# Two-layer compressed interaction network: the early loads reordered, and two pairs of round 0 multiplied in native fp32

**Profile.** The page is one execution under the profiler, slowest core; times in us unless marked ns, Lnnn a source line. Parts: engine busy times, 40 slices in busy tenths (PEclk is TensorE's granted clock), DMA queues, the critical chain, the costliest instruction groups (busy, mean ns, idle before and its releaser), DMA issues.

```text
span 264.1 us, 3371 instructions; the slowest of 8 cores (258.1 to 264.1 us)
## 1 busy us (share of the span) xinstructions
PE 251.6 (95%) x908; PEld 171.6 (65%) x908; DVE 231.9 (88%) x225; ACT 227.0 (86%) x492; POOL 226.2 (86%) x106
## 2 busy tenths in 40 slices
PE   8979967999999999999999999999999999999994
PEld 3335544777767768686777767776777767787572
DVE  4799968899699999898979989989997999999771
ACT  2398919959999999999989998989999898997961
POOL 1538885995998989899999899899889899999790
PEclk9999995999999999999999999999999999999999
DMA  7989995762919375493928385593929184301000
GB/s 170 263 269 238 311 257 200 214 234 56 365 48 279 122 214 203 92 365 63 341 77 280 120 217 200 126 322 52 352 65 311 44 225 158 72 0 42 7 0 10
DMA packets 18084, 46.13 MB, mean 175 GB/s; under 512 B 3184, under 2 KB 3408, under 8 KB 18064
## 3 DMA queue, kind: packets, MB, share of 16 engines
q1 hardware_dynamic: 18064, 45.90, 57.0%
HBM read 38.85 MB, written 0.10 MB: 147 GB/s over the span
## 4 chain that ended last, share of the span: by engine, by line
PE 76%; ACT 8%; DMA 7%; issue 3%; DVE 2%; SPq 2%; POOL 1%; ACTq 0%; DVEq 0%
PE y L432 37%; PE y L422 20%; PE y L443 18%; DMA sq_parts<-sq_high 4%; DMA x_three<-x_thrice 3%; ACT zh L490 3%; ACT top L542 2%; PE y L459 1%; ACT hidden_ps L509 1%; DVE z L707 1%; POOL zl L285 1%; ACT direct L522 1%; ACT hidden L513 1%; DVE x_rot L715 1%; POOL sq_low L633 0%
## 5 line engine op out<-in xcount | busy, mean ns | idle before, releaser
L285 POOL TENSOR_TENSOR zl<-z,zh 128x1024 fp32r<-128x1024 f32 x89 | 210.7, 2401 | 18.9 <-ACT zh L490 17.8
L490 ACT ACTIVATE zh<-z 128x1024 fp32r<-128x1024 f32 x89 | 94.1, 1070 | 6.9 <-DVE z L707 6.6
L432 PE MATMUL y<-zh,w2h 128*128 128x512 f32 x184 | 83.3, 453 | 1.4 <-ACT zh L490 1.1
L432 PE MATMUL y<-zh,w2l 128*128 128x512 f32 x184 | 72.6, 394 | 0.0
L707 DVE TENSOR_TENSOR z<-swapped_ps,x_rot 128x1024 f32<-128x1024 f32 x57 | 67.2, 1214 | 4.0 <-ACT swapped_ps L534 2.3
L422 PE MATMUL y<-z,raw_w 128*128 128x512 f32 x144 | 69.4, 604 | 0.0
L707 DVE TENSOR_TENSOR z<-hidden_ps,x_rot 128x1024 f32<-128x1024 f32 x53 | 63.6, 1214 | 1.4 <-POOL zl L285 1.4
L443 PE MATMUL y<-zl,w2h 128*128 128x512 f32 x184 | 55.5, 399 | 0.4 <-DVE zl L285 0.4
L285 DVE TENSOR_TENSOR zl<-z_ps,zh 128x1024 fp32r<-128x1024 f32 x31 | 37.8, 1220 | 11.7 <-ACT zh L490 11.6
L432 PEld LDWEIGHTS y<-zh,w2h 128*128 128x128 f32 x184 | 35.0, 190 | 18.5 <-issue 9.8
L432 PEld LDWEIGHTS y<-zh,w2l 128*128 128x128 f32 x184 | 35.0, 190 | 12.2 <-issue 5.8
(11 more groups left out here) (39 smaller groups left out, 173.7 us busy)
## 6 DMA issues: line engine op xcount, KB each, us to landing
x_rot<-x_rots SPq DMA_DIRECT2D x60, 512.0 KB, 5.9
x_row<-x_rows SPq DMA_DIRECT2D x16, 256.0 KB, 7.0
swapped<-hidden SPq DMA_DIRECT2D x32, 64.0 KB, 2.1
swapped<-hidden SPq DMA_DIRECT2D x16, 128.0 KB, 2.4
sq_parts<-sq_high SPq DMA_DIRECT2D x28, 64.0 KB, 4.3
raw_w<-w SPq DMA_DIRECT2D x4, 256.0 KB, 8.4
sq_parts<-sq_low SPq DMA_DIRECT2D x14, 64.0 KB, 4.6
x_sq<-x_own SPq DMA_DIRECT2D x3, 256.0 KB, 4.9
```

The source lines that it names most:

```text
L285: eng.tensor_tensor(zl[:, slot(step), :], from_z, zh[:, slot(step), :].bitcast(F32), ALU.subtract).then_inc(s_low[step.kind], 1)
L432: mm = pe.matmul(y, w[:, step.k * PAIR + j, :], zh[:, slot(step), j * C:(j + 1) * C], start=step.first() and j == 0 and w is wh, stop=Fals ...
L490: act.activation(zh[:, slot(step), :], from_z, ACT.Copy).then_inc(s_high, 1)
```

**Timings so far.**

- time, median of 3 runs: 263.45 us (263.18 to 264.74)
- profiled execution: its own time, span of its slowest core: 265.87 us, 264.1 us
- spans of the cores 0 to 7: 259.5, 258.4, 258.9, 264.0, 258.5, 259.1, 258.1, 264.1 us
- granted clock, cores 3 and 7; others: 0.987; 0.999 to 1.000
- PE busy on core 7: 251.6 us (95%)
- DVE, ACT, POOL busy on core 7: 231.9, 227.0, 226.2 us
- PE busy on core 4, from 20 to 35 us and from 35 to 42 us: 13.54 of 15, 6.67 of 7 us
- PE busy on core 7, from 60 to 140 us: 80.0 of 80 us

**Task.**

```python
# inputs (1024, 32, 64); each core takes 128 of the batch. Two layers, 128 outputs each.
for i, (w, b) in enumerate(zip(weights, biases)):
    z = jnp.einsum('bhd,bfd->bhfd', hidden, x).reshape(B, hidden.shape[1] * F, D)
    y = relu(jnp.einsum('bcd,oc->bod', z, w) + b[None, :, None])
    if i != n_layers - 1:
        hidden, direct = (y[:, :size // 2, :], y[:, size // 2:, :])
    else:
        direct = y
    finals.append(direct)
return jnp.concatenate(finals, axis=1).sum(-1)
```

**Modification.** Kinds of round 0: the pairs in the places 2 and 7, both "V", become "N". In SyncE's program the groups 2 and 3 of chunk 2 are no longer loaded in the preamble. The loads ahead are gathered in `load_ahead(r)`, which is called after the moves of the squares in each round; in round r it loads the row and the groups 0 and 1 of chunk r+3, and the groups 2 and 3 of chunk r+2. In round 0 the groups 2 and 3 of chunk 2 come there too. The move of `hidden` stands ahead of the moves of the squares, as it did in effect.

```diff
 KINDS = (
-    "NNVPNPNVNP", "PVPNPVPPNP", "PVPNPVPPNP", "PVPNPNPVNP",
+    "NNNPNPNNNP", "PVPNPVPPNP", "PVPNPVPPNP", "PVPNPNPVNP",
...
+            def load_ahead(r):
+
+                if r + 3 < NCHUNK:
+                    sp.wait_ge(s_row_ps, r + 1)
+                    load_row(r + 3)
+                    for s in STEPS:
+                        if (s.layer, s.chunk) == (2, r) and s.k in (HIDDEN_HALF, HIDDEN_HALF + 1):
+                            sp.wait_ge(s_prod, s.n + 1)
+                            load_rot(r + 3, s.group())
+                for s in STEPS:
+                    if (s.layer, s.chunk) == (2, r - 1) and s.k >= HIDDEN_HALF + 2:
+                        sp.wait_ge(s_prod, s.n + 1)
+                        load_rot(r + 2, s.group())
+                if r == 0:
+                    for g in range(2, GROUPS):
+                        load_rot(2, g)
...
             for g in range(2, GROUPS):
                 load_rot(1, g)
-            for g in range(2, GROUPS):
-                load_rot(2, g)
             for step in STEPS:
-                ahead = step.chunk + XBUF
-                if ahead < NCHUNK and step.layer == 1 and step.last():
-
-                    sp.wait_ge(s_row_ps, step.chunk + 1)
-                    load_row(ahead)
-                if ahead < NCHUNK and step.layer == 2 and step.k >= HIDDEN_HALF:
-
-                    sp.wait_ge(s_prod, step.n + 1)
-                    load_rot(ahead, step.group())
+                if step.at == RELU_HIDDEN_AT and 0 <= step.round < NCHUNK - 1:
+                    swap(step.round + 1)
                 if step.at == MOVE_SQUARES_AT and 0 <= step.round < NCHUNK - 2:
                     move_squares(step.round + 2)
                     for g in range(1, GROUPS_SQ):
                         if step.round == squares_round(g) - 2:
                             load_x_sq(g)
-                if step.at == RELU_HIDDEN_AT and 0 <= step.round < NCHUNK - 1:
-                    swap(step.round + 1)
+                    load_ahead(step.round)
```

**Estimate beforehand.** TensorE was taken to bound every core from about 50 us, so late entry counts. Relieved queue and native pairs bring the slowest spans to 258 to 258.8 us; 258.4 + 1.8 us beyond the span gives 260.2 us, range 258.6 to 262.5.

**After the run.** Run time went down by 1.5%.

The kernel after took 259.77 us, the median of 5 runs, against 263.18 us for the kernel before in the same comparison. The ratio is 0.9845, 95% interval 0.9808 to 0.9881, so it is 1.2 to 1.9% faster. The other four lie between 259.06 and 259.78 us.

What follows compares the result with a forecast made beforehand.

Steps and rivals of the forecast that it cites:

- the same two waits: On core 7, ScalarE waits 5.4 us for the swapped hidden rows and TensorE 3.4 us for the moved squares.
- the fall of the clock: After the idle time on core 7, the granted clock averages 0.69 from 42 to 50 us, losing 2.5 us.
- The late cores: Cores 3 and 7, ending 5 to 6 us late, should end with the rest at about 258.5 us, gaining 5.5 us.
- The relief of the queue: 1 MB less ahead of the swap, at least 0.5 MB more before the squares: some 3 and 5 us earlier.
- The term that was mis-sized: the native pairs: In round 0, 0.66 us more TensorE work against about 1 us of idle time regained: net gain 0.3 to 0.5 us.
- The forecast's other side: Moved loads fill the queue ahead of round 1's swap, some core idles and drops its clock: 264.1 us.

**Why the prediction was right, and where it was not.**

**The main cause.** There are two, of like size. The first: loads that nobody needed for two rounds stood in SyncE's queue ahead of the small moves that round 1 needed. With just 1 MB of them issued behind the moves, and nothing else changed, the kernel took 261.26 us against 264.48 us for the kernel before, and no core waited for the squares; before, two cores had waited 3.4 and 3.8 us for them and then run at a clock of about 0.7 for 8 us. The second: each of the two pairs made native takes an instruction of 1.1 us from DVE, which TensorE follows in round 0. The new order of the loads alone gave a ratio of 0.9905 (0.9869 to 0.9942) to the kernel before, and with the native pairs 0.9845 (0.9808 to 0.9881). These intervals just overlap, but the medians of all cores, 258.75 and 256.4 us, are 2.35 us apart. The median of the slowest core went from 262.3 to 259.95 us by the loads, and to 257.8 us with the pairs.

The prediction named the first cause, with the same two waits and the fall of the clock as its terms, and that is why its direction held. That its time came out so near (260.2 us forecast, 259.77 measured, range 258.6 to 262.5) is luck in part: it gave nearly the whole gain to the loads, and some 0.4 us to the pairs.

**The late cores.** The forecast was that they would keep their clock and end with the rest. They do: core 7 went from 264.1 to 256.3 us, and seven of the eight cores lie between 256.0 and 256.5 us. The relief of the queue was sized too low. The swapped rows were to land some 3 us earlier, and a wait of 5.4 us called nearly covered by that; it would have left 2.4 us. On core 7 the swap's moves took 2.0 to 2.4 us in place of 8.7 to 10.0, and the squares' moves 2.0 us in place of 8.3, where 5 us were forecast. The 1 MB counted ahead of the swap was 1.5 MB, as two rows of 256 KB left that place too.

**The term that was mis-sized: the native pairs.** The forecast was a net gain of 0.3 to 0.5 us, 1 us of TensorE's idle time less 0.66 us for the longer native matmuls. TensorE in fact reached the matmul on the squares of chunk 2 1.9 us sooner on a core that had not been stalled (18.66 us before, 16.76 after, from the start of layer 2), and the median span of all cores fell from 258.75 us with the new loads alone to 256.4 us with both, 2.35 us. Putting one of the two pairs back to its split form cost 1.15 to 1.2 us of that median, in either place (1.2 us at the matmul on the squares). The step that failed was to reckon from TensorE's idle time. In round 0 TensorE follows DVE, which is busy all of the 17 us from 18 to 35 us on every core, before and after. A split pair with its low part on DVE takes a second DVE instruction of 1.2 us; dropping it brings every later product forward by 1.1 us (instructions of DVE start 1.13 us apart; on core 4 the first product of the next layer 1 starts 10.65 us after DVE's first shuffle of round 0 before, and 8.38 us after it with both pairs native). ScalarE is spared a rounding for each native pair too, but it can't have held those products up: on core 4 it waited 1.4 us for DVE in that stretch before and 2.6 us after, and DVE never waited for it. The 1.7 us that core 4's TensorE was idle there are gone; where the 0.66 us of longer matmuls went the trace does not show, as the ends of matmuls are modelled.

**What was left out: the two parts are not a sum.** The prediction added a gain from the loads and one from the pairs. The pairs alone made the kernel slower, 265.94 us against 264.48 us, ratio 1.0054 (1.0018 to 1.0091), as TensorE came sooner to squares that landed hardly sooner: the matmul on them started at 38.6 us in the median core, against 38.3 us before, and all eight cores waited for them, 0.7 to 3.5 us, and in 44 of 72 core spans of the executions the mean clock was under 0.995, against 40 of 168 for the kernel before, and 4 of 32 after. With the queue cleared, the same edit took the ratio to the kernel before from 0.9905 to 0.9845. Nor were the 1 MB of loads the whole of the queue's part: with the native pairs and that 1 MB in front, moving the other loads behind the squares took the time from 265.94 to 261.56 us.

**Two errors that cancelled.** The forecast put the slowest core at 258.4 us, level with the others. The typical core came out lower, at 256.4 us, and the slowest 1.4 us above it, at 257.8 us. In three of the four executions that core had a mean clock of 0.992 or 0.993, in the fourth one of 1.000. In the profiled execution it is core 6, whose clock was low in the first 20 us: TensorE idled 2.24 us ahead of the first product's matmuls, waiting for the folded weights, and eight records then took 5.40 us where core 4 took 3.70 us.

```profile
10.53 5.40 PE L429 MATMUL y<-z,folded_w 128*128 128x512 f32 x8 [2.24 <-POOL folded_w L652]
```

```profile
10.00 3.70 PE L429 MATMUL y<-z,folded_w 128*128 128x512 f32 x8 [0.19 <-POOL folded_w L652]
```

No run of this study changed that start, so that the wait there causes the fall is read from the trace, not shown by a run.

**The forecast's other side**, that the moved loads fill the queue ahead of round 1's swap and stall a core there, did not come: from 18 us on no core's TensorE waited for a DMA in the profiled execution. On core 7 the DMA engines were 0.74 busy from 35 to 50 us, and TensorE did not stand still.

**What to carry to other kernels.**

Where one queue issues both large loads ahead and small moves that the next stage waits for, count the bytes issued ahead of each small move, and issue nothing before it that isn't needed before it; take the landing time of the small one (2 us against 4 to 9 here) as the gauge. A faster compute stage ahead of such a full queue can lose time, so clear the queue first and judge the two edits together. In a stage where one engine follows another, price an edit by what it takes from the leading engine, not by the follower's idle time.

**What the runs showed of the hardware that was not expected.**

- The cost of a TensorE wait goes beyond the wait. With the native pairs alone, core 1 stood 3.38 us, then had a mean granted clock of 0.57 over the next 8 us: a lower level of half the full speed for most of it, with the matmul on the squares at 0.79 us in place of 0.39 and a native pair at 3.41 in place of 1.72. Its span was 263.2 us, where core 0, which had waited 0.7 us and kept its clock, needed 256.9 us: of those 6.3 us, 0.5 is a later arrival at the wait and 2.7 are a longer wait, and the rest fits the clock's loss, (1 - 0.57) x 8 = 3.4 us. The length of the wait does not settle it alone: five other cores of that execution waited 1.9 to 3.5 us, and all five had a mean clock of 0.79 over the same 8 us. The Trainium skill, "TensorE: Matmul & The Clock Gate", Part 1, says that TensorE's clock is gated to half unless activity keeps it open; the granted clock here agrees, 1.2 GHz after the wait and 2.4 GHz before it.
- Cores that run one program with the same queue differ: squares issued at about 31 us on every core of the kernel before kept TensorE waiting 3.4 and 3.8 us on the cores 3 and 7 and not at all on the cores 1, 4 and 6. Which cores are hit changes from execution to execution, so a single profile shows where the weak place is, but not how often it is hit.
